# Output projection of an attention layer: one full-precision pass, or three rounded passes

**Profiler page.** The page is one execution under the profiler, slowest core; times in us unless marked ns, Lnnn a source line. Parts: engine busy times, 40 slices in busy tenths (PEclk is TensorE's granted clock), DMA queues, the critical chain, the costliest instruction groups (busy, mean ns, idle before and its releaser), DMA issues.

```text
span 2088.0 us, 25271 instructions
## 1 busy us (share of the span) xinstructions
PE 1828.1 (88%) x6814; PEld 894.4 (43%) x6815; DVE 1249.5 (60%) x2693; ACT 786.3 (38%) x1486; POOL 626.9 (30%) x588
## 2 busy tenths in 40 slices
PE   5699999999986589999997689999999986699997
PEld 3344444444432334444444344444444434444443
DVE  5666676757442989999996435544545334634333
ACT  3154345434533854545544033233333432211110
POOL 2044325433432046666665211011101002511111
PEclk9799999999988589999999799999999997599999
DMA  5100110000002990000001000000000006432220
GB/s 162 44 31 7 37 36 31 7 16 10 17 1 68 341 376 4 0 0 0 0 0 46 0 1 0 1 0 1 1 0 0 1 1 251 158 89 72 83 82 28
DMA packets 57213, 104.53 MB, mean 50 GB/s; under 512 B 14382, under 2 KB 18478, under 8 KB 55216
## 3 DMA queue, kind: packets, MB, share of 16 engines
q1 hardware_dynamic: 51456, 86.75, 12.6%
q0 software_dynamic: 5680, 16.85, 2.1%
HBM read 51.60 MB, written 53.82 MB: 50 GB/s over the span
## 4 chain that ended last, share of the span: by engine, by line
PE 65%; DVE 11%; issue 11%; POOL 6%; ACT 5%; DMA 0%; DVEq 0%; ACTq 0%; POOLq 0%; SPq 0%
PE bank L520 10%; PE bank L631 10%; PE bank L1527 7%; PE bank L1543 4%; PE bank L1102 3%; PE bank L608 3%; PE bank L600 3%; DVE mtmp L838 3%; PE bank L567 2%; PE bank L604 2%; PE bank L1120 2%; PE bank L1086 2%; PE bank L537 2%; PE bank L573 1%; PE bank L569 1%
## 5 line engine op out<-in xcount | busy, mean ns | idle before, releaser
L520 PE MATMUL bank<-xnT,wq 128*128 128x512 f32 x512 | 251.6, 627 | 4.3 <-DVE mtmp L838 1.5
L339 POOL TENSOR_TENSOR probs<-probs,mk_a 128x512 f32<-128x512 f32 x128 | 162.9, 1299 | 250.6 <-ACT probs L717 250.5
L631 PE MATMUL bank<-wo,attnT 128*128 128x512 f32 x512 | 228.2, 600 | 0.0
L631 PEld LDWEIGHTS bank<-wo,attnT 128*128 128x128 f32 x512 | 98.8, 195 | 112.1 <-issue 107.8
L520 PEld LDWEIGHTS bank<-xnT,wq 128*128 128x128 f32 x512 | 93.1, 196 | 124.5 <-issue 113.1
L1527 PE MATMUL bank<-w_in,mxT 128*128 x312 | 142.6, 600 | 2.1 <-DVE mxT L1593 2.1
L600 PE MATMUL bank<-probs,va 128*32 128x512 f32 x512 | 125.9, 609 | 11.5 <-ACT probs L726 9.8
L719 ACT ACTIVATE probs<-bank 128x512 f32<-128x512 f32 x160 | 87.8, 597 | 123.2 <-PE bank L573 95.0
L361 POOL TENSOR_TENSOR rcl<-rc,rch 128x256 fp32r<-128x256 f32 x32 | 23.3, 728 | 364.0 <-ACT rch L783 364.0
L814 DVE SCALAR_TENSOR_TENSOR ql<-bank,bq,qh 128x512 fp32r<-128x512 f32 x32 | 24.0, 751 | 178.3 <-ACT qh L702 177.3
L1260 DVE MATCH_REPLACE8 Wk<-m,Wk 128x512 f32<-128x512 f32 x192 | 128.2, 675 | 0.0
(11 more groups left out here) (245 smaller groups left out, 3603.5 us busy)
## 6 DMA issues: line engine op xcount, KB each, us to landing
sorted_tokens<-pad_row SPq DMA_DIRECT2D x3, 8514.0 KB, 49.1
x_res<-sorted_tokens SPq DMA_DIRECT2D x39, 258.0 KB, 2.7
sorted_tokens<-pad_row SPq DMA_DIRECT2D x1, 8772.0 KB, 57.6
x_res<-in_x SPq DMA_DIRECT2D x8, 1024.0 KB, 5.5
w_in<-in_w_in SPq DMA_DIRECT2D x8, 1024.0 KB, 14.7
w_down<-in_w_down SPq DMA_DIRECT2D x8, 512.0 KB, 14.9
mk_t<-in_mask SPq DMA_DIRECT2D x8, 308.0 KB, 3.0
wk<-in_wk SPq DMA_DIRECT2D x2, 1024.0 KB, 8.5
```

The lines of the kernel that those rows point to most:

```text
L339: pool.tensor_tensor(pr[:, u % 10, :], pr[:, u % 10, :], (mk_a if j < 4 else mk_b)[:], ALU.add)\
L520: mm = pe.matmul(qm(u)[:], wq[:, c, P * q:P * q + P], xnT[:, c, :], start=(c == 0), stop=(c == C - 1), skip_group_check=True)
L631: mm = pe.matmul(out_bank(t)[:], attnT[:, q, P * t:P * t + P], wo[:, q, :], start=(q == 0), stop=(q == QUADS - 1))
```

**Timings so far.**

| | before |
|---|---|
| median of three executions | 2089.44 us |
| the profiled execution | 2089.74 us |
| its span | 2088.0 us |
| TensorE matmul (PE) busy | 1828.1 us, 88% |
| VectorE (DVE) busy | 1249.5 us, 60% |
| ScalarE (ACT) busy | 786.3 us, 38% |
| GpSimd (POOL) busy | 626.9 us, 30% |
| share of PE in the chain that ended last | 65% |
| share of DVE in it | 11% |
| matmuls of the projection (L631), 512 instructions | 228.2 us |
| mean granted TensorE clock | 0.932 of full speed |

**Computes.**

```python
x = x + _L0_xattn_ref(_layernorm(x), ctx_1024, mask, wq, wk, wv, wo)      # 16 heads of 32, masked
x = x + _L0_ffn_ref(_layernorm(x), ...)                                   # gated by top-32 scores
x = x + _L1_xattn_ref(_layernorm(x), ctx_1024, ctx_1024, W_Q, b_Q, ...)   # 16 heads of 32, biases
x = x + _L1_ffn_ref(_layernorm(x), ...)                                   # 8 experts, top 1
# in both attentions:
weights = jax.nn.softmax(logits, axis=-1)
attn = jnp.einsum('bnft,btnh->bfnh', weights, v)
return jnp.einsum('bfnh,nhd->bfd', attn, wo)       # the output projection; layer 1 adds b_O
```

**Change tried.** The projection's operands are split in a rounded high part and a rounded remainder: the weights `wo` once for each layer on GpSimd (`woh`, `wol`), the scaled values of each group and quad on ScalarE (`ah`) and VectorE (`al`). A product is the sum of three passes in the rounded format: high x high, high x low, low x high. VectorE makes the remainder of quad q-1 after it has scaled quad q. To make room, the layer-1 output bias shares a buffer with a mask tile and is loaded later, and the row of padding is made after the FFN's bias rows, in their place.

```diff
+        same = ExitStack()
+        wo = same.enter_context(nc.sbuf_tensor("wo", [P, C, D], F32))
+        same.close()
+        wol = sb("wo_low", [P, C, D], F32R)
+        woh = sb("wo_high", [P, C, D], F32R)
...
             def ahead(g, b):
                 rstd(g)
                 rstd(g + 1)
+                pool.tensor_copy(woh[:], wo[:]).then_inc(sem("wo_split"), 1)
+                pool.wait_ge(sem("wo_split"), 2 * layer + 1)
+                pool.tensor_tensor(wol[:], wo[:], woh[:], ALU.subtract).then_inc(sem("wo_split"), 1)
...
-            def project(g, tiles):
-                G = layer * GROUPS + g
-                for t in tiles:
-                    for q in range(QUADS):
-                        if t == 0:
-                            pe.wait_ge(sem("a_at"), at(ATT, "a_at", G, q + 2))
-                        mm = pe.matmul(out_bank(t)[:], attnT[:, q, P * t:P * t + P], wo[:, q, :], start=(q == 0),
-                                       stop=(q == QUADS - 1))
-                    mm.then_inc(sem("o_done"), 1)
+            def project_high(g, t):
+
+                G = layer * GROUPS + g
+                if t == 0:
+                    pe.wait_ge(sem("wo_split"), 2 * (layer + 1))
+                for q in range(QUADS):
+                    if t == 0:
+                        pe.wait_ge(sem("a_ah"), at(ATT, "a_ah", G, q + 1))
+                    w = ah[:, q, P * t:P * t + P]
+                    pe.matmul(out_bank(t)[:], w, woh[:, q, :], start=(q == 0), stop=False, skip_group_check=True)
+                    pe.matmul(out_bank(t)[:], w, wol[:, q, :], start=False, stop=False,
+                              skip_group_check=True)
+
+            def project_low(g, t):
+
+                G = layer * GROUPS + g
+                for q in range(QUADS):
+                    if t == 0:
+                        pe.wait_ge(sem("a_al"), at(ATT, "a_al", G, q + 1))
+                    mm = pe.matmul(out_bank(t)[:], al[:, q, P * t:P * t + P], woh[:, q, :],
+                                   start=False, stop=(q == QUADS - 1), skip_group_check=True)
+                mm.then_inc(sem("o_done"), 1)
...
                 spread_sums(g)
-                project(g, (0, 1))
+                project_high(g, 0)
+                project_high(g, 1)
+                project_low(g, 0)
+                project_low(g, 1)
                 if more:
                     turn_max(n)
-                project(g, (2, 3))
+                for t in (2, 3):
+                    project_high(g, t)
+                    project_low(g, t)
...
                     act.activation(rch[:, cols], rc[:, cols], ACT.Copy).then_inc(sem("a_rh"), 1)
                     if half == 0 and more:
                         high_queries(n, 3)
+                for q in range(QUADS):
+                    act.wait_ge(sem("a_at"), at(ATT, "a_at", G, q + 2))
+                    act.activation(ah[:, q, :], attnT[:, q, :], ACT.Copy).then_inc(sem("a_ah"), 1)
                 if more:
                     high_shift(n)
...
+            def low_values(g, q):
+                G = layer * GROUPS + g
+                dve.wait_ge(sem("a_ah"), at(ATT, "a_ah", G, q + 1))
+                dve.tensor_tensor(al[:, q, :], attnT[:, q, :], ah[:, q, :], ALU.subtract).then_inc(sem("a_al"), 1)
...
                     dve.tensor_tensor(attnT[:, q, :], attnT[:, q, :], bank[6 + q % 2][:], ALU.mult)\
                         .then_inc(sem("a_at"), 1)
+                    if q >= 1:
+                        low_values(g, q - 1)
+                low_values(g, QUADS - 1)
                 if more:
                     maxima(n, 3, (1, 2, 3, 4))
                     join_maxima(n)
```

More of the change, by code:

```diff
@@ L54 @@
            a_mt=1, a_mh=1, sc_done=20, a_ev=20, a_sm=20, p_done=20, pv_done=4, a_raw=8, a_cs=2, a_rc=2, a_rh=2, a_rl=2,
-           spread=4, a_at=4, o_done=4, o_free=4, o_bn=4, o_mv=4)
+           spread=4, a_at=4, a_ah=4, a_al=4, o_done=4, o_free=4, o_bn=4, o_mv=4)
 STAT = dict(t_xn=4, t_tp=4, t_te=4, t_xc=8, t_cp=2, t_gs=2)
@@ L99, in program @@
         zero = sb("zero", [P, C])
-        pad_row = sb("pad_row", [P, ROW])
         bn = sb("bn", [P, GT, 6])
@@ L122, in program @@
         wq = sb("wq", [P, C, D])
-        wo = sb("wo", [P, C, D])
+        same = ExitStack()
[3 more added lines that the diff above has]
+        woh = sb("wo_high", [P, C, D], F32R)
         kh = sb("kh", [P, B, QUADS, QK], F32R)
@@ L133, in program @@
         bq = sb("bq", [P, C])
-        bo = sb("bo", [P, D])
         mx = sb("mx", [P, GT, H])
@@ L149, in program @@
         sums = lent.enter_context(nc.sbuf_tensor("sums", [P, GW], F32))
+        lent.enter_context(nc.sbuf_tensor("lent_gap", [P, GW], F32))
+        ah = lent.enter_context(nc.sbuf_tensor("attn_high", [P, QUADS, GW], F32R))
         lent.close()
         pr = work.enter_context(nc.sbuf_tensor("probs", [P, 10, GW], F32))
-        attnT = work.enter_context(nc.sbuf_tensor("attnT", [P, GT, D], F32))
+        attnT = same.enter_context(nc.sbuf_tensor("attnT", [P, GT, D], F32))
+        same.close()
+        al = work.enter_context(nc.sbuf_tensor("attn_low", [P, GT, D], F32R))
         mtmp = work.enter_context(nc.sbuf_tensor("mtmp", [P, 2, D], F32))
@@ L155, in program @@
         mk_a = work.enter_context(nc.sbuf_tensor("mk_a", [P, GW], F32))
+        bo = mk_a
         mk_b = work.enter_context(nc.sbuf_tensor("mk_b", [P, GW], F32))
@@ L160, in program @@
         kf = work.enter_context(nc.sbuf_tensor("kf", [P, 2, KEYS], F32))
-        work.enter_context(nc.sbuf_tensor("beyond", [P, 12046], F32))
+        work.enter_context(nc.sbuf_tensor("beyond", [P, 11026], F32))
         ctx_sb = work.enter_context(nc.sbuf_tensor("ctxT", [P, B, C, KEYS], F32))
@@ L184, in program @@
         lb = sb("lb", [P, 2, D])
+        pad_row = lb[:].rearrange("p n d -> p (n d)")[:, 0:ROW]
         lbr = sb("lbr", [P, 2, D], F32R)
@@ L272, in pool_constants @@
             pool.memset(zero[:], 0.0).then_inc(sem("const"), 1)
-            pool.memset(pad_row[:], 0.0).then_inc(sem("c_0"), 1)
             pool.memset(expo[:], -0.5).then_inc(sem("const"), 1)
             pool.memset(eps_c[:], EPS).then_inc(sem("const"), 1)
-            pool.wait_ge(sem("c_0"), 2)
-            pool.memset(pad_row[:, D + 2:D + 3].bitcast(I32), NOWHERE).then_inc(sem("const"), 1)
+            pool.wait_ge(sem("c_0"), 1)
             pool.affine_select(out=ident[:], in_=ident[:], compare_op=ALU.not_equal, fill=1.0, base=0,
@@ L312, in pool_att_setup, with pool_padding @@
             pool.sem_inc(sem("kv_over"), 1)
+        def pool_padding(pool):
+            pool.wait_ge(sem("bias_lo"), 1)
+            pool.memset(pad_row, 0.0).then_inc(sem("pad_made"), 1)
+            pool.wait_ge(sem("pad_made"), 1)
+            pool.memset(pad_row[:, D + 2:D + 3].bitcast(I32), NOWHERE).then_inc(sem("pad_made"), 1)
         def hold(eng, name, value):
@@ L328, in rstd @@
                     hold(pool, "a_xn", at(ATT, "a_xn", G, GT))
+                    pool.wait_ge(sem("bo_in"), 16)
                     xg = xr[:, bass.ds(g * GT, GT), :]
@@ L387, in pe_kv @@
             pe.wait_ge(sem("k_in"), (layer + 1) * 32)
-            pe.wait_ge(sem("const"), 5)
+            pe.wait_ge(sem("const"), 4)
             for b in range(B):
@@ L475, in enter_groups @@
             if layer == 1:
-                eng.wait_ge(sem("qo_bias_in"), 32)
+                eng.wait_ge(sem("qo_bias_in"), 16)
         def pe_att_start(pe, layer):
@@ L1673, in load_qo @@
                     sp.dma_start(bq[:], bq1).then_inc(sem("qo_bias_in"), 16)
-                    sp.dma_start(bo[:], bo1.partition_broadcast(P)).then_inc(sem("qo_bias_in"), 16)
             load_kv(0)
@@ L1722, in _ @@
             load_kv(1)
+            sp.wait_ge(sem("pad_made"), 2)
             for r in range(E // 2):
@@ L1725, in _ @@
                 rows = xs_dram[r * REGION:last, :].rearrange("(t p) d -> p t d", p=P)
-                sp.dma_start(rows, pad_row[:].unsqueeze(1).broadcast_to([P, (last - r * REGION) // P, ROW]))\
+                sp.dma_start(rows, pad_row.unsqueeze(1).broadcast_to([P, (last - r * REGION) // P, ROW]))\
                     .then_inc(sem("slots_zeroed"), 16)
+            sp.wait_ge(sem("slots_zeroed"), 16 * (E // 2))
             sp.sem_inc(sem("ffn_over"), 1)
@@ L1730, in _ @@
             load_qo(1)
+            sp.wait_ge(sem("kv_over"), 8)
+            sp.dma_start(bo[:], bo1.partition_broadcast(P)).then_inc(sem("bo_in"), 16)
             sp.sem_inc(sem("att1_over"), 1)
@@ L1744, in _ @@
             pool_batch_norm(pool)
+            pool_padding(pool)
             pool_ffn_group(pool, 0, None)
@@ L1804, in _ @@
             act_att(act, 0)
-            leave(act, "att0_over", "a_rh", 2 * GROUPS)
+            leave(act, "att0_over", "a_ah", QUADS * GROUPS)
             act.sem_inc(sem("t_te"), 4)
@@ L1825, in _ @@
             act_att(act, 1)
-            leave(act, "att1_over", "a_rh", 4 * GROUPS)
```

(1 more changed line is left out.)

**After the run.** About level: a run takes 0.27% more time than it did.

The changed kernel takes 2095.28 us, the median of ten executions (2090.84 to 2101.57), against 2089.98 us for the kernel before (ten executions, 2086.88 to 2092.14). The ratio is 1.0027, with a 95% interval of 1.0014 to 1.0040: slower by 5.3 us.

The account below looks back on a forecast made before the run. PE was taken to limit steady groups, with DVE's delays giving back most of the 45 us saved. Terms +7 - 4 - 2 = +1 us, plus 2 us for slower clock, gave 2092 us, between 2080 and 2108.

Parts of the forecast that it names:

- splitting the weights hides behind the start of a layer: At each layer's start: splitting the weights on POOL is hidden; no time was added for it in the sum.
- the saving of the passes is given back at the end of each group: Attention group tails: matrix work falls from 13.9 to 11.0 us, 45 us over 16 groups, most given back there.
- slower clock: Whole kernel: 2 us added for a slower clock after the new stalls.
- the other terms: Tails: layer 0 loses 7 us, layer 1 gains 4, each layer's last group gains 0.9; slower clock adds 2.
- The terms by layer: Seven groups of each layer: layer 1 gains 0.6 us per group, 4 us; layer 0 loses 1.0 per group, 7 us.
- the stalls ahead of the transposes of the maxima: Layer 1 tails: PE stalls about 1.9 us on tile 0; transposes move 0.5 us later, or 0.8 by DVE's chain.
- The lower clock after the new pause: Layer 0, after about 3 us of new PE idle before the transposes: PE's clock falls, 12 of 24 passes cost double.
- the strongest case: Strongest way to end slower: lowered PE clock costs 2.8 us more in each of layer 0's seven groups, 2112 us.

**Why the prediction was right, and which step failed.**

The forecast was 2092 us with a range of 2080 to 2108; 2095.28 us was measured. The range held and the size came out near, but partly for another reason than the one forecast. The forecast gave most chance to a time within 0.2% of the kernel before; it came out 0.27% slower, to which it had given 0.33.

**The main cause of the measured 5.3 us is the place of the weight split.** GpSimd's two operations on the 128x2048 weights, 1.89 and 4.55 us, coincide with VectorE's normalisation of the second group, which stands still meanwhile: 7.41 us in place of 1.91. TensorE waits for what follows, 11.65 us in place of 6.15. The first shift of the scores comes 6.28 us later, at 104.94 us; some 1.4 us of this go with a lower clock ahead of the split, as an execution with the same stall and nearly the clock of the kernel before (0.84 against 0.86 in the stretch from 50 to 60 us) had its first shift 4.9 us late. With the split delayed until that normalisation was done, and all else of the change in place, the kernel took 2087.62 us, 0.9990 of the kernel before (0.9981 to 0.9999). With operations of the split's size alone added to the kernel before, it took 5.0 us more than that kernel. The prediction had said that splitting the weights hides behind the start of a layer and gave it nothing. **That step failed.** It had not looked at what VectorE does while GpSimd splits. In layer 1 GpSimd waits for the same normalisations anyway before it adds the output bias, and splits only behind that: all four normalisations there took 1.92 us as before.

**That the saving of the passes is given back at the end of each group: right.** The forecast priced three rounded passes at 0.69 us against 0.87, 45 us over the kernel, and after the new waits expected the kernel to end 1 us slower, 3 with slower clock. With the split delayed the rest of the change came out 1.6 us faster than before by the medians, 2.1 by the ratio (between 0.2 and 4 us by its interval), out of those 45. So the other terms were together some 3 to 5 us too pessimistic, and the stall that the forecast had left out made up for it: that the number came out within 3.3 us is partly luck. Without VectorE's four remainders for each group, all passes kept, the kernel took 2068.64 us against 2098.25 beside it. So the remainders on VectorE hold the saving back: in layer 0 they lengthen its chain from the scaling to the maxima, in layer 1 they make TensorE wait for the later scaled values. Without the third pass, remainders kept, it took 2067.68 us, and not the 2036 us that the passes alone would have given.

**The terms by layer.** Layer 1 was forecast to gain 0.6 us for each group and gained 1.1 in six of seven, because the stalls ahead of the transposes of the maxima were sized too long: TensorE was held about 1.2 us on the first tile and not 1.9, since VectorE does its first two multiplications back to back, as before, and only then the first remainder. The transposes moved by 0.15 us there and not by 0.5 to 0.8. Layer 0 was forecast to lose 1.0 us for each group, 7 us; two traced executions lost 11.9 and 13.9 us, and the one with the later split 9.3. The mechanism held: TensorE idles 2.67 us for the maxima. But the transposes came only 1.8 us later and not 2.4: VectorE had waited 0.8 us between its four multiplications before (0.17, 0.46 and 0.17 us), and the remainders fill these waits. So four of the seven groups lost only 0.3 to 0.5 us. Two where the clock fell lost 2.8 and 3.7 us, and the first lost 3.7, of which 1.7 passed before the scaling, with the clock longer at its lower level. The term was too high for a plain group and too low for the sum.

**The lower clock after the new pause: seen, and rarer than the strongest case had it.** Behind three of the seven pauses the granted clock fell from 1.00 to its lower level, in each of two traced executions of the changed kernel, and intervals with such a stretch are about 1.8 us longer than the others (74.1 against 72.3 us). That is 4 to 5 us, where the forecast had put 2 us into its sum and some 20 us, 2.8 in each of seven groups, into its strongest slower case, which did not come. The page's slices of 0.7, on which that case leaned, are no group ends: they are the openings of the two layers (52 to 104 us and 1148 to 1200 us), and layer 1's groups begin behind that, in slice 24 (its first shift is at 1213.16 us) and not in slice 28.

**What to carry to other kernels.**

Before a large operation is given to GpSimd "in its idle time", look at what VectorE runs in the same microseconds: a VectorE operation from SBUF to SBUF on the critical path can stand still for about the whole length of GpSimd's instruction (4.71 us beside one of 4.55 here), and one wait that moves GpSimd's work a few microseconds took the cost away. Cheaper matrix passes are worth only what lies behind the last wait for another engine: count them ahead of and behind that wait separately. Work that makes operands for cheaper passes is dear when it stands on the chain that the next stage's start hangs on.

**What the runs showed of the hardware.**

- A 128x512 normalisation of VectorE took 0.54 us alone, 1.86 us when started inside a GpSimd cast of 1.89 us and 4.71 us when started inside a GpSimd subtraction of 4.55 us; with a GpSimd operation of 3.66 us in that place the four together took 0.9 us less. VectorE's maxima, an addition that reads PSUM and SBUF (0.68 us) and a reduction (0.69 us), kept their length beside the same GpSimd operations.
- After 2.67 to 3.05 us idle TensorE ran its first passes at full clock, and at times about 1.2 us later the clock was at the lower level for some 3.5 us; this came behind three of seven such pauses in each of two executions, and behind one of seven in a third. After 1.27 to 1.31 us idle in the same place it stayed full all seven times; after 4.43 to 4.93 us it was at the lower level all seven times.
- Rounded 128x512 passes with a new weight load each start 0.23 us apart at full clock and 0.43 us apart at the lower one.
